# A group-normalised attention block: 1/std moved from x into the first query, key and value weights

## The diff under test

High and low parts are now taken of the centred x, x - mean, straight from the image (query stage) or from the reloaded half (key and value stage); `x_blk` is no longer written by VectorE or GpSimd. In the query stage ScalarE makes the high part of two of the four channel chunks and VectorE that of the other two. 1/std, which belongs to the input channel, is multiplied into the rows of the first query weights (ScalarE for the high part, VectorE for the low one) and of the first key and the value weights (GpSimd, before their split). The order of the work at the start and between the images changes with it: of the first image's eight maxima, two instead of four come before the first hidden layer's cast.

```diff
+    # GpSimd: weights of the keys and values, a quarter of the columns at a time
+            def scale_input_weights(b, pair):
+                pool.wait_ge(wkv_in, b * 16 + 16)
+                pool.wait_ge(coef_ready, b + 1)
+                ...
+                nc.gpsimd.tensor_tensor(weights, weights, vaff[...].broadcast_to([P, NC, W_COLS]), ALU.mult)
+                nc.gpsimd.tensor_tensor(keys, keys, per_channel, ALU.mult).then_inc(wv_scaled, 1)
+                ...
+                nc.gpsimd.tensor_tensor(weights, weights, per_channel, ALU.mult).then_inc(wv_scaled, 1)
-                with pool.Fori(0, NBLK - 1) as blk:
-                    for h in range(2):
-                        normalise(b, blk + 1, h)
+                with pool.Fori(0, NBLK) as blk:
                     h_low(b, blk + NBLK)
...
     # ScalarE
             def q_weights_high(b):
                 act.wait_ge(wq_in, b * 16 + 16)
-                nc.scalar.copy(wq_hi[:], w_raw[:, 0:NWQ]).then_inc(wq_hi_done, 1)
+                nc.scalar.copy(wq_hi[:, WQ2:], w_raw[:, WQ2:NWQ]).then_inc(wq2_hi_done, 1)
+                act.wait_ge(coef_ready, b + 1)
+                for c in range(NC):
+                    nc.scalar.activation(wq_hi[:, WQ1 + c], w_raw[:, WQ1 + c], ACT.Copy, scale=rstd[:, c:c + 1])\
+                        .then_inc(wq_hi_done, 1)
...
-            def x_high_block(b, n, hi, parts=(slice(0, BLK),)):
-                act.wait_ge(xq_norm, b * Q_STEPS + n + 1)
+            def x_high_block(b, n, block, hi):
                 act.wait_ge(q1_ready, START + results(b, n, 0) - 2 * NO)
-                for part in parts:
-                    nc.scalar.copy(hi[:, :, part], x_blk[:, :, part]).then_inc(xh_ready, 2 // len(parts))
+                for c in range(NC // 2):
+                    last = nc.scalar.activation(hi[:, c], x_img[:, c, bass.ds(block * BLK, BLK)], ACT.Identity,
+                                                bias=neg_mean[:, c:c + 1])
+                last.then_inc(xh_ready, 2)
             def x_high_half(b, blk, h):
-                act.wait_ge(xkv_norm, b * (2 * (NBLK - 1)) + 2 * (blk - 1) + h + 1)
+                act.wait_ge(x_in[h], b * (16 * (NBLK - 1)) + blk * 16)
                 act.wait_ge(v_ready, (b * NBLK + blk) * TPB - TPB + 2 * (h + 1))
                 cols = slice(h * HALF, (h + 1) * HALF)
-                nc.scalar.copy(x_hi[:, :, cols], x_blk[:, :, cols]).then_inc(xh_ready, 1)
+                for c in range(NC):
+                    last = nc.scalar.activation(x_hi[:, c, cols], x_blk[:, c, cols], ACT.Identity,
+                                                bias=neg_mean[:, c:c + 1])
+                last.then_inc(xh_ready, 1)
...
     # VectorE
-            def x_normalise(b, n, source):
+            def x_high_rest(b, n, block, hi):
+                dve.wait_ge(q1_ready, START + results(b, n, 0) - 2 * NO)
+                nc.vector.tensor_tensor(hi[:, NC // 2:], x_img[:, NC // 2:, bass.ds(block * BLK, BLK)],
+                                        neg_mean[:, NC // 2:]...broadcast_to([P, NC // 2, BLK]), ALU.add)...
+            def x_low_block(b, n, block, hi, lo):
                 dve.wait_ge(xl_ready, START + q_half(b, n, 0))
                 for c in range(NC):
-                    last = nc.vector.tensor_scalar(x_blk[:, c], source(c), neg_mean[:, c:c + 1], rstd[:, c:c + 1],
-                                                   ALU.add, ALU.mult)
+                    ...
+                    last = nc.vector.scalar_tensor_tensor(out=lo[:, c], in0=x_img[:, c, bass.ds(block * BLK, BLK)],
+                                                          scalar=neg_mean[:, c:c + 1], in1=hi[:, c].bitcast(F32),
+                                                          op0=ALU.add, op1=ALU.subtract)
             def x_low_half(b, blk, h):
                 dve.wait_ge(xh_ready, kv_half(b, blk, h) + 1)
-                nc.vector.tensor_tensor(x_lo[:, :, cols], x_blk[:, :, cols], x_hi[:, :, cols].bitcast(F32),
-                                        ALU.subtract).then_inc(xl_ready, 1)
+                for c in range(NC):
+                    last = nc.vector.scalar_tensor_tensor(out=x_lo[:, c, cols], in0=x_blk[:, c, cols],
+                                                          scalar=neg_mean[:, c:c + 1],
+                                                          in1=x_hi[:, c, cols].bitcast(F32), op0=ALU.add,
+                                                          op1=ALU.subtract)
+                last.then_inc(xl_ready, 1)
...
     # VectorE, query stage of an image
-                    x_normalise(b, n, image_block(n))
                     global_sum(b, pair - 1, (0, 1))
-                    x_low_block(b, n, x_hi, x_lo)
+                    x_high_rest(b, n, n, x_hi)
+                    x_low_block(b, n, n, x_hi, x_lo)
                     q1_high(b, n - 1)
...
     # VectorE, start of the first image
             next_max()
             channel_variances(0)
-            next_max()
+            x_high_rest(0, 0, 0, x_hi)
             group_variance(0)
-            next_max()
+            x_low_block(0, 0, 0, x_hi, x_lo)
             coefficients(0)
-            first_blocks(0, [lambda: None, next_max])
+            x_high_rest(0, 1, 1, x_hi_odd)
+            q_weights_low(0)
+            x_low_block(0, 1, 1, x_hi_odd, x_lo_odd)
+            next_max()
             q1_high(0, 0)
-            for _ in range(NBLK - 4):
+            for _ in range(NBLK - 2):
                 next_max()
```

More of the change, by code:

```diff
@@ L172, in build @@
         first_stats, first_max, x_max_done = sem("first_stats"), sem("first_max"), sem("x_max_done")
-        glob_step, wv_scaled = sem("glob_step"), sem("wv_scaled")
+        glob_step, wv_gain, wv_scaled = sem("glob_step"), sem("wv_gain"), sem("wv_scaled")
+        pool_ready = sem("pool_ready")
         stat_step = sem("stat_step")
@@ L182, in build @@
         x_in = [sem("x_in0"), sem("x_in1")]
-        x_arrived = sem("x_arrived")
-        xq_norm, xkv_norm, xh_ready, xl_ready = sem("xq_norm"), sem("xkv_norm"), sem("xh_ready"), sem("xl_ready")
+        mean_known, xh_half = sem("mean_known"), sem("xh_half")
+        xh_ready, xl_ready = sem("xh_ready"), sem("xl_ready")
+        wq2_hi_done, wq2_split = sem("wq2_hi_done"), sem("wq2_split")
         q1_ready, q2_ready, k1_ready, k2_ready = sem("q1_ready"), sem("q2_ready"), sem("k1_ready"), sem("k2_ready")
@@ L209, in key_cols @@
             return slice(j * BLK, (j + 1) * BLK)
-        HALVES = (slice(0, HALF), slice(HALF, BLK))
         def score_cols(j):
@@ L251, in add_residual @@
                     .then_inc(y_ready, 1)
[L253 to L261, removed]
             def h_low(b, n):
@@ L270, in q_weights_low @@
             def q_weights_low(b):
[L271 to L275, removed]
+                pool.wait_ge(wq2_hi_done, b + 1)
+                nc.gpsimd.tensor_tensor(wq_lo[:, WQ2:], w_raw[:, WQ2:NWQ], wq_hi[:, WQ2:].bitcast(F32), ALU.subtract)\
+                    .then_inc(wq2_split, 1)
+            def scale_input_weights(b, pair):
                 pool.wait_ge(wkv_in, b * 16 + 16)
+                pool.wait_ge(coef_ready, b + 1)
+                pool.sem_inc(pool_ready, 1)
                 cols = bass.ds(pair * W_COLS, W_COLS)
+                keys = w_raw[:, NWQ + WK1:NWQ + WK1 + NC, cols]
                 weights = w_raw[:, NWQ + WV:NWQ + WV + NC, cols]
+                per_channel = rstd[:].rearrange("p (c a) -> p c a", a=1).broadcast_to([P, NC, W_COLS])
                 nc.gpsimd.tensor_tensor(weights, weights, vaff[:, 0:1, cols].broadcast_to([P, NC, W_COLS]), ALU.mult)\
-                    .then_inc(wv_scaled, 1)
+                    .then_inc(wv_gain, 1)
+                nc.gpsimd.tensor_tensor(keys, keys, per_channel, ALU.mult).then_inc(wv_scaled, 1)
+                pool.wait_ge(wv_gain, b * NPAIR + pair + 1)
+                pool.sem_inc(pool_ready, 1)
+                nc.gpsimd.tensor_tensor(weights, weights, per_channel, ALU.mult).then_inc(wv_scaled, 1)
             def kv_weights_low(b, pair):
@@ L326, in image @@
                     h_low(b, pair * 2 - 1)
-                    scale_values_weights(b, pair - 1)
+                    scale_input_weights(b, pair - 1)
                     h_low(b, pair * 2)
                     kv_weights_low(b, pair - 1)
-                scale_values_weights(b, NPAIR - 1)
+                scale_input_weights(b, NPAIR - 1)
                 kv_weights_low(b, NPAIR - 1)
-                with pool.Fori(0, NBLK - 1) as blk:
-                    for h in range(2):
-                        normalise(b, blk + 1, h)
+                with pool.Fori(0, NBLK) as blk:
                     h_low(b, blk + NBLK)
-                h_low(b, 2 * NBLK - 1)
                 pool.wait_ge(wo_hi_done, b + 1)
@@ L602, in kv_weights_high @@
             def kv_weights_high(b, pair):
-                act.wait_ge(wv_scaled, b * NPAIR + pair + 1)
```

(98 more changed lines are left out.)

## The computation

```python
xf = group_norm(x)                                   # 32 groups of 16 channels: (x - m) / sqrt(s + eps)
g_vec = mean(softmax(xf, axis=2) * xf, axis=2)       # one vector per image
kv_in = concatenate([broadcast(g_vec), xf], axis=1)  # 1024 channels
# proj(x, w, g, b) = relu(einsum('oc,bcn->bon', w, x) * g + b)
q = proj(proj(xf, q_w1, q_g1, q_b1), q_w2, q_g2, q_b2)
k = proj(proj(kv_in, k_w1, k_g1, k_b1), k_w2, k_g2, k_b2)
v = proj(kv_in, v_w, v_g, v_b)
attn = softmax(einsum('bcn,bcm->bnm', q, k) * 256 ** -0.5, axis=-1)
out = x + proj(einsum('bnm,bcm->bcn', attn, v), o_w, o_g, o_b)
```

## The kernel as it stood

| | |
|---|---|
| Median of 3 runs | 2035.58 us (2035.46 to 2036.99) |
| The profiled execution's own time | 2037.15 us |
| Its span | 2035.4 us |
| Mean granted TensorE clock | 0.982 |
| TensorE matmul, busy | 1920.5 us (94%) |
| VectorE, busy | 1198.6 us (59%) |
| ScalarE, busy | 896.9 us (44%) |
| GpSimd, busy | 898.9 us (44%) |
| Query projections, first image | 45 to 135 us |
| Key and value projections, first image | 135 to 256 us |
| Query projections, second image | 1050 to 1124 us |
| Key and value projections, second image | 1124 to 1256 us |

### Profiler output for the unedited kernel

One profiled execution on the slowest core, in us unless ns is written; L12 is line 12 of the kernel. 1 busy time (PEld: TensorE's weight loads), 2 busy tenths in 40 slices (PEclk: granted clock), 3 DMA queues, 4 the chain that ended last, 5 costly groups with the idle time before them and its releaser, 6 DMA issues.

```text
span 2035.4 us, 31065 instructions
## 1 busy us (share of the span) xinstructions
PE 1920.5 (94%) x9656; PEld 1620.7 (80%) x9656; DVE 1198.6 (59%) x2244; ACT 896.9 (44%) x1283; POOL 898.9 (44%) x516
## 2 busy tenths in 40 slices
PE   1789989999999999999988998999999999999997
PEld 1678878888888888888766787888888888888885
DVE  8976656565656555655559666555454555555542
ACT  1654443444344444444447443344444344434442
POOL 0245524444344444444444552444445443444453
PEclk9889989999999999999989999999999999999998
DMA  6022234444545545455472232344444444444443
GB/s 235 32 72 74 66 84 124 128 111 131 130 131 124 139 98 139 113 141 131 130 254 76 83 89 51 90 108 121 126 114 127 108 119 98 120 121 120 116 117 83
DMA packets 223146, 232.74 MB, mean 114 GB/s; under 512 B 21504, under 2 KB 189696, under 8 KB 223104
## 3 DMA queue, kind: packets, MB, share of 16 engines
q1 hardware_dynamic: 223104, 232.23, 42.4%
HBM read 72.76 MB, written 25.17 MB: 48 GB/s over the span
## 4 chain that ended last, share of the span: by engine, by line
PE 86%; issue 4%; DVE 3%; POOL 2%; DMA 2%; ACT 1%; SPq 1%; POOLq 0%; DVEq 0%; ACTq 0%
PE ps L779 51%; PE ps L846 23%; PE ps L847 11%; DVE x_blk L989 1%; DMA x_img<-in_x_dram 1%; PE ps L857 1%; SPq L423 1%; POOL h_lo L267 1%; POOL pt_lo L292 1%; POOL w_lo L286 1%; DMA pt_raw<-probs 1%; SPq L362 0%; DVE max_part L1307 0%; ACT e_img L598 0%; DMA w_raw<-in_w_proj_dram 0%
## 5 line engine op out<-in xcount | busy, mean ns | idle before, releaser
L292 POOL TENSOR_TENSOR pt_lo<-pt_raw,pt_hi 128x1024 fp32r<-128x1024 f32 x256 | 619.4, 2437 | 813.2 <-ACT pt_hi L633 813.2
L846 PE MATMUL ps<-v_hl,pt_hi 128*128 128x512 f32 x2048 | 734.3, 402 | 10.7 <-POOL pt_lo L292 10.7
L1098 DVE TENSOR_SCALAR_CACHE_REDUCE probs<-ps 128x512 f32<-128x512 f32 x512 | 352.2, 691 | 542.3 <-PE ps L779 525.2
L847 PE MATMUL ps<-v_hl,pt_lo 128*128 128x256 f32 x2048 | 576.1, 281 | 0.0
L846 PEld LDWEIGHTS ps<-v_hl,pt_hi 128*128 128x128 f32 x2048 | 386.1, 189 | 103.7 <-issue 11.3
L779 PE MATMUL ps<-k_hi,q_hi 128*128 128x512 f32 x1024 | 402.5, 393 | 14.1 <-DVE probs L1098 14.1
L633 ACT CAST pt_hi<-pt_raw 128x1024 fp32r<-128x1024 f32 x256 | 267.1, 1044 | 333.7 <-DMA pt_raw<-probs 317.5
L779 PE MATMUL ps<-k_hi,q_lo 128*128 128x512 f32 x1024 | 401.3, 392 | 0.0
L779 PE MATMUL ps<-k_lo,q_hi 128*128 128x512 f32 x1024 | 400.8, 391 | 0.0
L847 PEld LDWEIGHTS ps<-v_hl,pt_lo 128*128 128x128 f32 x2048 | 388.6, 190 | 0.6
L1109 DVE STREAM_TRANSPOSE probs<-probs 128x1024 f32<-128x1024 f32 x256 | 318.9, 1246 | 116.0 <-ACT probs L626 101.9
(11 more groups left out here) (129 smaller groups left out, 2167.5 us busy)
## 6 DMA issues: line engine op xcount, KB each, us to landing
pt_raw<-probs SPq DMA_DIRECT2D x1024, 128.0 KB, 2.7
x_res<-in_x_dram SPq DMA_DIRECT2D x96, 256.0 KB, 3.3
x_img<-in_x_dram SPq DMA_DIRECT2D x16, 1024.0 KB, 10.6
out_dram<-y_out SPq DMA_DIRECT2D x64, 256.0 KB, 2.5
x_blk<-in_x_dram SPq DMA_DIRECT2D x28, 512.0 KB, 3.8
q_scratch<-lin SPq DMA_DIRECT2D x32, 256.0 KB, 2.0
q_raw<-q_scratch SPq DMA_DIRECT2D x64, 128.0 KB, 2.5
w_raw<-in_w_proj_dram SPq DMA_DIRECT2D x2, 1280.0 KB, 10.2
```

The costliest lines, as they stand in the source:

```text
L292: nc.gpsimd.tensor_tensor(pt_lo[:, place(c)].rearrange("p m (a j) -> p m a j", a=NQ), pt_raw[:, c].rearrange("p a m j -> p m a j"), pt_hi[ ...
L846: nc.tensor.matmul(bank, pt_hi[:, place(c), k], v_hl[:, m], start=(m == 0), stop=False)
L847: last = nc.tensor.matmul(bank[:, 0:TC], pt_lo[:, place(c), k], v_hl[:, m, 0:TC], start=False, stop=(m == NT - 1))
L1098: nc.vector.tensor_scalar(score_cols(j), ps[:, S_BANK + j % RING_S], SCALE, None, ALU.mult, ALU.max, accum_out=blk_max[:, j:j + 1]).then_i ...
```

## Forecast, written ahead of the run

VectorE was taken to limit the query projection, TensorE after the change; in the key and value stage TensorE was full without slack. 2035.6 - 21 (query) + 12 (key and value) = 2026.5 us, range 2016 to 2035 us.

## Measured

New time over old: 1.0087, so slower.

The changed kernel takes 2052.76 us (median of 4 runs, 2051.39 to 2055.77) against 2036.16 us for the kernel before (median of 4): ratio 1.0087, 95% interval 1.0072 to 1.0102. It is slower by 16.6 us, where 2026.5 us was forecast. The profiled execution took 2055.77 us, its span is 2054.0 us, and its mean granted clock is 0.979.

The account below looks back on a forecast made before the run.

Parts of the forecast that it names:

- The key and value stage: Key and value stage: split pieces add 0.85 us per block before the next key projection, seven blocks, two images: 12 us more.
- the gain in the query stage: Query projection: VectorE falls from about 10 us to 6.8 us a block, TensorE becomes the limit, 21 us less.
- 14 us of waits: Query stage: of TensorE's 23.5 us waiting for low parts, 9.3 us stays and 14 us is to go.
- 5 us of low granted clock in the first image: First image, clock at 0.85 to 0.91 there: some 5 us to be regained.
- 2 us of a wait for weights: 2 us of the wait for weights to come back, counted within the 21 us less.
- lost at block 2: First image's query stage: the start gains 5 us and loses them ahead of block 2, behind six maxima instead of four.
- GpSimd's normalising: Key and value stage: GpSimd's normalising, taken away, was said to be off the chain to the next key projection.
- The way to a slower end: Both stages: pieces cost 17 us, delayed key projections 4 us, only 12 us of query waits return: 2044 us; chance of slower 0.11.
- 4 us for delayed first key projections: Slower case: longer weight scaling on GpSimd delays both first key projections by 2 us, 4 us in all.

## Afterwards

### Why the prediction was wrong

**The main cause of the measured loss.** The key and value stage. There the change puts four activations and four subtractions of 256 columns in the place of one copy and one subtraction of 1024, on the chain that releases the next key projection and that had next to no slack: the last subtraction ended 0.13 us before that projection began. A block went from 14.06 to 15.20 us, TensorE's waits there from 1.9 to 15.3 us over the run. With these splits alone put back in their old form, and all else as changed, the kernel took 2037.24 us, 15.5 us of the 16.6 us lost. This step was forecast in kind and nearly in size: 12 us from 0.85 us a block; ScalarE's four pieces took 1.71 us as assumed, VectorE's 1.67 us and not about 1.44 us, so a block lost 1.14 us.

**The step that failed: the gain in the query stage.** The prediction counted the normalising at the 4.27 us that it took in the loop, priced what replaces it at durations seen without neighbours (a high part of 1.2 us, a low part of 2.4 us), let the sums stand at 1.15 us, and concluded that VectorE would need 6.8 us a block (the terms as priced add up to 6.65 us) and 21 us would come back: 14 us of waits, 5 us of low granted clock in the first image, 2 us of a wait for weights. Nothing came back: with the key and value stage restored, the remainder of the change measured 1.0001 of the kernel before (0.9989 to 1.0013). There the waits that were to vanish came to 14.8 us where the kernel before had 14.2 us, and the granted clock of the first image was what it had been (0.92 from 92 to 113 us in both). 4.27 us was not the normalising's own time. It ran beside GpSimd's subtraction of the hidden layer, and with that subtraction cut from 512 to 64 columns in the kernel before the normalising took 1.92 us. The trace of the kernel before had shown as much at its start, where GpSimd has nothing to do:

```profile
45.18 1.92 DVE L989 TENSOR_SCALAR x_blk<-x_img,neg_mean,rstd 128x512 f32<-128x512 f32 x4
```

So on VectorE alone the change takes away 1.92 + 2.28 us and puts in 1.22 + 2.73 us: 0.25 us a block. The rest of the 4.27 us belonged to the meeting with GpSimd, and it stayed: what stands behind the cast of the hidden layer meets the subtraction which that cast releases. That is now the two sums (2.13 and 2.31 us, 1.21 us alone), and the high part then meets the split of the weights (2.58 us, 1.22 us alone). The stretch from the cast to the low part of an even block lasts 10.3 us (1100.57 to 1110.90 us), in the kernel before 10.2 us (1091.69 to 1101.88 us), against 8.4 us of TensorE's work.

The proof is the shortened subtraction: with it at 64 of 512 columns, the rest left out, the changed kernel took 2034.80 us and the kernel before 2014.79 us, 18 and 23 us less, and a pair of blocks in the first image came to 17.18 and 17.23 us. Freed of the meeting, the old and the new form of the loop are equally fast; TensorE is then busy 16.6 us of the pair, so the 0.25 us a block that VectorE saves can show nowhere. Most of the 20 us that still part the two kernels lie in the key and value stage (126.64 and 119.35 us in the first image). So about the 21 us that were forecast hung on GpSimd's subtraction and not on the normalising; but that run leaves work out, and no run here wins them with all the work done.

The Trainium skill, SBUF — State Buffer, section Who interferes with whom, gives the rule: "A DVE instruction with two SBUF inputs contends with a GpSimd instruction that reads SBUF". By that rule both the sums and the new parts, with two inputs each, contend; the traces agree (1.21 against 2.13 to 2.59 us for one and the same sum). The sentence does not reach the normalising, which reads one tensor and took 4.27 for 1.92 us all the same.

**Why less work elsewhere did not help.** A pair of blocks has two halves in series. In one, TensorE's projections run while VectorE prepares the odd block, with time to spare; then VectorE casts the hidden layer, which must wait for the second projection of the block before, and goes on to sums, high and low part, and TensorE waits for the last of these. Leaving out GpSimd's two multiplications by 1/std (2051.52 us) eased the first half only. Moving the hidden layer's subtraction to VectorE (2055.64 us) freed VectorE in the first half, where it then idled 2.28 us, and added 1.2 us to the second. Both kept the pair at 20.7 and 20.9 us. In the second image, after a wait of 2.5 us, the granted clock of a pair was 0.92 (a mean over its two levels, 1.2 and 2.4 GHz; 1.00 is the upper one throughout), and 72 matmuls kept TensorE busy 18.5 us; in the kernel before, with waits of 0.9 and 1.74 us, it was 1.00 and 16.9 us for 73. In the first image both kernels ran at 0.92 (92 to 113 us), with pairs of 20.6 and 20.7 us. The lower clock is not what kept the pair long: with the key and value stage restored the second image ran its pairs at 1.00, and they still took 20.4 us, with VectorE busy throughout. Putting the high and low parts ahead of the sums (2055.38 us) gave a clock of 1.00 as well, but ScalarE then reached its share of the high part late, and VectorE waited 2.07 us for it; whether another order would win was not tried.

**What came as forecast.** The first projection starts 4.6 us earlier (40.57 for 45.18 us), and that is more than lost at block 2, which starts at 71.74 for 70.03 us behind six maxima instead of four. GpSimd's normalising, taken away, was off the path. **What did not, in small:** the wait for the weights' low part, from which 2 us were to come back, grew from 7.8 to 9.3 us. GpSimd has two more multiplications ahead of it: from the last query block to the first key projection of the first image it took 12.5 us before, 13.1 us after, and 12.5 us with those two left out.

**The way to a slower end.** The prediction also said how the kernel could end slower, at 2044 us. That had the right mechanism and size for the key and value stage (17 us), but still gave the query stage 12 us of its waits back; without these its 2044 us would have been 2056 us, and its 4 us for delayed first key projections came to 0.5 us an image, by what leaving the two multiplications out gave back there.

### What to carry to other kernels

Before a removed operation is booked at its duration in the loop, look for the same instruction elsewhere in the trace without a neighbour: if it is shorter there, the difference belongs to what it met, and whatever takes its place will meet the same. And before one operation is split into pieces, look at how close its end lies to the start that it releases: here 0.13 us of slack made nearly every tenth of a microsecond of extra instructions count, in each of 14 blocks.

### What the runs showed of the hardware

GpSimd pays in this meeting as well. Two of its subtractions of 512 columns took 2.55 us back to back in the key and value stage of the kernel before, 2.84 us beside the normalising, whose pieces take 0.5 us each, and 3.65 us beside the sums. Cut to 64 columns, two of them took 0.96 us beside the normalising and still 1.70 us beside the sums; an eighth of 2.55 us would be 0.3 us, so by that estimate most of it was waiting. GpSimd's spans are rough. The times fit two engines of which each waits for the other's instruction to end (beside the short subtractions the sums took only 1.26 and 1.33 us), but no run shows the order itself.

Splitting cost more a piece than expected: three more activations on ScalarE added 0.66 us, 0.22 us each, and three more operations on VectorE 0.45 us, 0.15 us each (cast and subtraction became activation with bias and a three-operand form, so the form may have a share). Within the new form it is much the same: on ScalarE two activations of 512 columns took 1.33 us and four of 256, as many columns, 1.71 us, 0.19 us for each piece more. The Trainium skill, Perfetto Trace Analysis, section Optimizing Scalar/DVE Operations, states about 93 ns for ScalarE and about 60 ns for VectorE per instruction on SBUF as engine-busy time, and a latency in the profile of about twice that; the pieces here, one behind the other, cost about the doubled figures or somewhat more.
